# fp16 halves in place of fp32r halves in the three-term products of a fused attention and FFN kernel

**Trace summary.** How to read it: one execution, slowest core, us unless ns; L and a number is a source line. 1 busy time by engine, 2 the same in 40 slices (tenths; PEclk the granted TensorE clock), 3 DMA queues, 4 the chain that set the end, 5 groups by cost and what they waited for, 6 DMA issues and landing times.

```text
span 507.1 us, 14045 instructions
## 1 busy us (share of the span) xinstructions
PE 471.6 (93%) x4990; PEld 409.0 (81%) x4990; DVE 429.2 (85%) x865; ACT 402.6 (79%) x584; POOL 415.7 (82%) x929
## 2 busy tenths in 40 slices
PE   0367989999999999999999999999999999999997
PEld 0356768888888888888989888888898888888886
DVE  4989988889888888888989888888898888887685
ACT  1456988988888888888887888888888888888952
POOL 6554679899989989899997898989999899888651
PEclk9967999999999999999999999999999999999999
DMA  8211011222322113222222222222222221122100
GB/s 303 81 43 43 13 29 45 64 74 75 74 59 48 51 36 65 64 63 64 65 64 45 62 34 53 63 55 53 53 54 54 52 46 29 37 53 53 44 22 32
DMA packets 78276, 29.35 MB, mean 58 GB/s; under 512 B 67712, under 2 KB 77696, under 8 KB 78208
## 3 DMA queue, kind: packets, MB, share of 16 engines
q1 hardware_dynamic: 77920, 28.39, 22.2%
q10 hardware_dynamic: 288, 0.08, 0.1%
HBM read 7.49 MB, written 4.19 MB: 23 GB/s over the span
## 4 chain that ended last, share of the span: by engine, by line
PE 82%; DVE 1%; ACT 1%; issue 1%; POOL 1%; DVEq 0%; POOLq 0%
PE gt L348 12%; PE up L348 11%; PE bank_b L592 11%; PE gt L545 11%; PE bank_q L348 8%; PE bank_b L354 6%; PE gt L354 6%; PE scores L499 5%; PE gt L567 5%; PE bank_b L348 4%; PE gt L549 1%; PE up L499 1%; PE scores L348 0%; PE up L567 0%; ACT pv_t L1196 0%
## 5 line engine op out<-in xcount | busy, mean ns | idle before, releaser
L1318 ACT ACTIVATE probs<-scores 128x1024 f32<-128x1024 f32 (+1 forms) x101 | 102.5, 1015 | 3.4 <-PE scores L499 2.1
L1503 POOL TENSOR_SCALAR_AFFINE_SELECT probs<-probs 128x512 f32<-128x512 f32 x128 | 81.4, 638 | 3.0 <-ACT probs L1318 2.7
L1510 POOL TENSOR_SCALAR_AFFINE_SELECT probs<-probs 128x512 f32<-128x512 f32 x120 | 75.9, 634 | 3.7
L592 PE MATMUL bank_b<-probs,vals 128*32 128x128 f32 x1952 | 59.7, 274 | 0.4 <-DVE vals L928 0.3
L592 PEld LDWEIGHTS bank_b<-probs,vals 128*32 128x32 f32 x1952 | 51.4, 110 | 7.0 <-DVE vals L928 6.1
L1196 ACT ACTIVATE qk_stack<-bank_q 128x512 f16<-128x512 f32 x64 | 35.2, 597 | 21.8 <-DVE bank_q L907 21.8
L781 DVE TENSOR_TENSOR xT_lo<-gt,xT_hi 128x512 fp32r<-128x512 f32 (+1 forms) x34 | 22.3, 657 | 31.1 <-ACT xT_hi L1196 31.1
L545 PE MATMUL gt<-wdn_hi,hT_hi 128*128 128x256 f32 x160 | 47.8, 299 | 0.6 <-DVE hT_lo L833 0.6
L545 PE MATMUL gt<-wdn_hi,hT_lo 128*128 128x256 f32 x160 | 45.1, 282 | 0.0
L545 PE MATMUL gt<-wdn_lo,hT_hi 128*128 128x256 f32 x160 | 45.0, 281 | 0.0
L348 PE MATMUL up<-wgu_hi,xT_hi 128*128 128x352 f32 x124 | 43.2, 349 | 0.3 <-DVE h_grid L822 0.3
(11 more groups left out here) (219 smaller groups left out, 1650.9 us busy)
## 6 DMA issues: line engine op xcount, KB each, us to landing
out<-y SPq DMA_DIRECT2D x32, 128.0 KB, 2.0
x_all<-x SPq DMA_DIRECT2D x20, 128.0 KB, 2.0
x_all<-x SPq DMA_DIRECT2D x3, 512.0 KB, 4.0
x_all<-wproj SPq DMA_DIRECT2D x1, 768.0 KB, 6.7
dn_raw<-wd SPq DMA_DIRECT2D x1, 704.0 KB, 8.3
probs<-wg SPq DMA_DIRECT2D x1, 640.0 KB, 5.3
probs<-wu SPq DMA_DIRECT2D x1, 640.0 KB, 7.2
qk_slots<-qk_stack SPq DMA_TRANSPOSE x32, 3.7
```

The costliest lines, as they stand in the source:

```text
L592: done = e.matmul(pv_bank(i)[32 * n:32 * n + 32, grp * P:(grp + 1) * P], va, pr, start=part == 0, stop=part == 1 or final(i))
L1318: e.activation(probs[j % P_BUFS][:, grp, :, side(j), :], score_banks(j, grp)[:, :, :, side(j), :].rearrange("p b e h q -> p (b e) h q"), A ...
L1503: e.affine_select(out=own, in_=own, compare_op=ALU.is_ge, fill=0.0, base=0, pattern=[[0, GRP], [-1, P]], channel_multiplier=1).then_inc(s_ ...
L1510: e.affine_select(out=part, in_=part, compare_op=ALU.is_gt, fill=0.0, base=0, pattern=[[0, GRP], [1, P]], channel_multiplier=-1).then_inc( ...
```

**Old kernel.**

| | before |
|---|---|
| measured time, median of 3 | 507.41 us (507.39 to 507.47) |
| span of the profiled execution | 507.1 us |
| TensorE busy, share of the span | 471.6 us, 93% |
| VectorE | 429.2 us, 85% |
| ScalarE | 402.6 us, 79% |
| GpSimd | 415.7 us, 82% |
| chain that ended last: TensorE's share | 82% |
| one turn of the pipeline: the transposes of xn stand in the chain at 251.07 and again at 265.21 us | 14.14 us |

**Computes.**

```python
xn = layernorm(x)
q, k, v = l2norm(xn @ Wq.T), l2norm(xn @ Wk.T), xn @ Wv.T      # 16 heads of 16, causal window of 128, ALiBi
s = softmax(q @ k.T + bias) @ v @ Wo.T
fq = fp4_quant_dequant                                          # blocks of 16, E2M1 grid
gate, up = fq(xn) @ fq(w_gate).T, fq(xn) @ fq(w_up).T           # 704 hidden features
g = silu(fq(silu(gate) * up) @ fq(w_down).T)
out = x + s * g
```

**Change tried.** All hi and lo tiles, of weights and of activations, become fp16. So that small lo halves stay in fp16's range, the operands are multiplied by powers of two as they are split: x by 2^8, weights by 2^4, h and the attention output by 2^2. ScalarE's copies do it by their scale; VectorE's subtraction becomes a scalar_tensor_tensor (bank × scale − hi). The factors are divided out again in later instructions that already exist (the scale of Silu, the product y, floors of the norms and of the quantization scale). The instructions, their order and their semaphores stay.

```diff
-        wproj = [sb(f"wproj_{p}", [P, KT, 3 * D], F32R) for p in ("hi", "lo")]
-        wo = [sb(f"wo_{p}", [P, KT, D], F32R) for p in ("hi", "lo")]
-        wgu = [sb(f"wgu_{p}", [P, KT, 2 * FF], F32R) for p in ("hi", "lo")]
+        wproj = [sb(f"wproj_{p}", [P, KT, 3 * D], F16) for p in ("hi", "lo")]
+        wo = [sb(f"wo_{p}", [P, KT, D], F16) for p in ("hi", "lo")]
+        wgu = [sb(f"wgu_{p}", [P, KT, 2 * FF], F16) for p in ("hi", "lo")]
...
-        xT = [[sb(f"xT_{p}{i}", [P, 2 * KT, P], F32R) for p in ("hi", "lo")] for i in range(2)]
+        xT = [[sb(f"xT_{p}{i}", [P, 2 * KT, P], F16) for p in ("hi", "lo")] for i in range(2)]
...
-        hT = [sb(f"hT_{p}", [P, FT + KT, P], F32R) for p in ("hi", "lo")]
+        hT = [sb(f"hT_{p}", [P, FT + KT, P], F16) for p in ("hi", "lo")]
...
-                e.tensor_tensor(lo, bank_c[:, turn_cols(u)], hi.bitcast(F32), ALU.subtract).then_inc(s_lo_x, 1)
+                e.scalar_tensor_tensor(lo, bank_c[:, turn_cols(u)], X_UP, hi, ALU.mult, ALU.subtract).then_inc(s_lo_x, 1)
...
-                e.tensor_tensor(y[i % Y_BUFS][:], wo_out(i), ffn_gate[i % FG_BUFS][:], ALU.mult
+                e.scalar_tensor_tensor(y[i % Y_BUFS][:], wo_out(i), 1.0 / HW, ffn_gate[i % FG_BUFS][:], ALU.mult, ALU.mult
...
-                copy(flat(xT[u % 2][0][:, turn_parts(u), :]), bank_c[:, turn_cols(u)]).then_inc(s_hi_x, 1)
+                copy(flat(xT[u % 2][0][:, turn_parts(u), :]), bank_c[:, turn_cols(u)], X_UP).then_inc(s_hi_x, 1)
...
-                e.activation(gate_of(t), gt, ACT.Silu).then_inc(s_silu, 1)
+                e.activation(gate_of(t), gt, ACT.Silu, scale=1.0 / XW).then_inc(s_silu, 1)
```

More of the change, by code:

```diff
@@ L6 @@
 from concourse import mybir
-F32, F32R, F16, BF16, I32 = (mybir.dt.float32, mybir.dt.float32r, mybir.dt.float16, mybir.dt.bfloat16,
-                             mybir.dt.int32)
+F32, F16, BF16, I32 = mybir.dt.float32, mybir.dt.float16, mybir.dt.bfloat16, mybir.dt.int32
 ALU = mybir.AluOpType
@@ L28 @@
 LN_EPS, NORM_EPS, SCALE_MIN = 1e-5, 1e-6, 1e-12
+X_UP, W_UP, H_UP = 2.0**8, 2.0**4, 2.0**2
+XW, HW = X_UP * W_UP, H_UP * W_UP
 SQ_BASE, SQ_GAIN = 1.375 * 2**22, 2**22 / 6
@@ L67 @@
 W_AMAX, W_WIDE, W_RSCALE = range(1, 4)
-W_NORM, W_SQUARE, W_MAGIC, W_UP, W_GRID, W_Q = range(1, 7)
+W_NORM, W_SQUARE, W_MAGIC, W_RAISED, W_GRID, W_Q = range(1, 7)
 SEED, Y_SQ, ARG, LINEAR, QUAD, CUBIC, STEP, Z_SQ, Z_ARG, LAST_FACTOR, ROOT, RSTEPS = *range(1, 12), 11
@@ L83, in build @@
         ident = sb("ident", [P, P])
-        wproj = [sb(f"wproj_{p}", [P, KT, 3 * D], F32R) for p in ("hi", "lo")]
-        wo = [sb(f"wo_{p}", [P, KT, D], F32R) for p in ("hi", "lo")]
-        wgu = [sb(f"wgu_{p}", [P, KT, 2 * FF], F32R) for p in ("hi", "lo")]
-        wdn = [sb(f"wdn_{p}", [P, n, D], F32R) for p, n in (("hi", FT), ("lo", FT - 1))]
+        wproj = [sb(f"wproj_{p}", [P, KT, 3 * D], F16) for p in ("hi", "lo")]
+        wo = [sb(f"wo_{p}", [P, KT, D], F16) for p in ("hi", "lo")]
+        wgu = [sb(f"wgu_{p}", [P, KT, 2 * FF], F16) for p in ("hi", "lo")]
+        wdn = [sb(f"wdn_{p}", [P, n, D], F16) for p, n in (("hi", FT), ("lo", FT - 1))]
         keyfac = sb("keyfac", [P, 2, HEADS])
@@ L799, in wide_h @@
                 e.wait_ge(s_amax_h, t + 1)
-                e.tensor_scalar(wide, amax, -TIE / 6.0, -TIE * SCALE_MIN, ALU.mult, ALU.min).then_inc(h_chain(t), 1)
+                e.tensor_scalar(wide, amax, -TIE / 6.0, -TIE * SCALE_MIN * XW, ALU.mult, ALU.min).then_inc(h_chain(t), 1)
             def rscale_h(t):
@@ L832, in lo_h @@
                 hi, lo = (flat(z[:, 0:4, :]) for z in hT)
-                e.tensor_tensor(lo, bank_a, hi.bitcast(F32), ALU.subtract).then_inc(s_lo_h, 1)
+                e.scalar_tensor_tensor(lo, bank_a, H_UP / XW, hi, ALU.mult, ALU.subtract).then_inc(s_lo_h, 1)
             def lo_tail(g):
@@ L841, in lo_tail @@
                 hi, lo = (flat(z[:, tail_parts(g), :]) for z in hT)
-                e.tensor_tensor(lo, bank_b[:, tail_cols(g)], hi.bitcast(F32), ALU.subtract).then_inc(s_lo_tail, 1)
+                e.scalar_tensor_tensor(lo, bank_b[:, tail_cols(g)], H_UP / XW, hi, ALU.mult, ALU.subtract).then_inc(s_lo_tail, 1)
             def lo_att():
@@ L846, in lo_att @@
                 hi, lo = (flat(z[:]) for z in att_T)
-                e.tensor_tensor(lo, bank_q[:], hi.bitcast(F32), ALU.subtract).then_inc(s_lo_att, 1)
+                e.scalar_tensor_tensor(lo, bank_q[:], H_UP / XW, hi, ALU.mult, ALU.subtract).then_inc(s_lo_att, 1)
             def q_h_last():
@@ L957, in lo_wproj @@
                 e.wait_ge(s_hi_wproj, kt + 1)
-                e.tensor_tensor(wproj[1][:, kt, :], pr_rows[:, kt, :], wproj[0][:, kt, :].bitcast(F32), ALU.subtract
+                e.scalar_tensor_tensor(wproj[1][:, kt, :], pr_rows[:, kt, :], W_UP, wproj[0][:, kt, :], ALU.mult,
+                                       ALU.subtract
                                 ).then_inc(s_lo_wproj, 1)
@@ L963, in lo_wo @@
                 hi, lo = (flat(z[:]) for z in wo)
-                e.tensor_tensor(lo, flat(wo_raw), hi.bitcast(F32), ALU.subtract).then_inc(s_lo_wo, 1)
+                e.scalar_tensor_tensor(lo, flat(wo_raw), W_UP, hi, ALU.mult, ALU.subtract).then_inc(s_lo_wo, 1)
             def lo_wd(n):
@@ L970, in lo_wd @@
                 e.wait_ge(s_lo_wd, n)
-                e.tensor_tensor(lo, b[:, 0:D], hi.bitcast(F32), ALU.subtract)
+                e.scalar_tensor_tensor(lo, b[:, 0:D], W_UP, hi, ALU.mult, ALU.subtract)
                 both = wdn[0][P - TAIL:P, k0 + 1, :]
-                e.tensor_tensor(both, b[P - TAIL:P, D:2 * D], both.bitcast(F32), ALU.subtract).then_inc(s_lo_wd, 1)
+                e.scalar_tensor_tensor(both, b[P - TAIL:P, D:2 * D], W_UP, both, ALU.mult, ALU.subtract).then_inc(s_lo_wd, 1)
             def scales_w(n):
@@ L1002, in round_w @@
                 e.wait_ge(s_lot[i], W_SQUARE)
-                e.scalar_tensor_tensor(b, square, SQ_BASE, b, ALU.add, ALU.add).then_inc(s_lot[i], W_UP - W_SQUARE)
-                e.wait_ge(s_lot[i], W_UP)
+                e.scalar_tensor_tensor(b, square, SQ_BASE, b, ALU.add, ALU.add).then_inc(s_lot[i], W_RAISED - W_SQUARE)
+                e.wait_ge(s_lot[i], W_RAISED)
                 e.scalar_tensor_tensor(b, square, SQ_BASE, b, ALU.add, ALU.subtract).then_inc(s_lot[i], 1)
@@ L1194, in scalar_program, with copy @@
         def scalar_program(e):
-            def copy(out, src):
-                return e.activation(out, src, ACT.Copy)
+            def copy(out, src, up=1.0):
+                return e.activation(out, src, ACT.Copy, scale=up)
             def square_x(t):
@@ L1219, in hi_wproj @@
                     e.wait_ge(l_wproj, 16)
-                copy(wproj[0][:, kt, :], pr_rows[:, kt, :]).then_inc(s_hi_wproj, 1)
+                copy(wproj[0][:, kt, :], pr_rows[:, kt, :], W_UP).then_inc(s_hi_wproj, 1)
             def hi_wgu(n):
@@ L1225, in hi_wgu @@
                 e.wait_ge(s_tr_wgu, n + 1)
-                copy(wgu[0][:, kt, r0 * P:r1 * P], WGU_BANKS[n][:, 0:(r1 - r0) * P]).then_inc(s_hi_wgu, 1)
+                copy(wgu[0][:, kt, r0 * P:r1 * P], WGU_BANKS[n][:, 0:(r1 - r0) * P], W_UP).then_inc(s_hi_wgu, 1)
             def negative():
                 e.wait_ge(l_ident, 16)
-                e.activation(neg_ident, ident[:], ACT.Copy, scale=-1.0).then_inc(s_neg, 1)
+                e.activation(neg_ident, ident[:], ACT.Copy, scale=-1.0 / W_UP).then_inc(s_neg, 1)
             def lo_wgu(n):
@@ L1235, in lo_wgu @@
                 e.wait_ge(s_sub_wgu, n + 1)
-                copy(wgu[1][:, kt, r0 * P:r1 * P], WGU_BANKS[n][:, 0:(r1 - r0) * P]).then_inc(s_lo_wgu, 1)
+                copy(wgu[1][:, kt, r0 * P:r1 * P], WGU_BANKS[n][:, 0:(r1 - r0) * P], W_UP).then_inc(s_lo_wgu, 1)
             def scale_w(n):
@@ L1253, in hi_wd @@
                 e.wait_ge(s_tr_wd, n + 1)
-                copy(flat(wdn[0][:, k0:k0 + 2, :]), b).then_inc(s_hi_wd, 1)
+                copy(flat(wdn[0][:, k0:k0 + 2, :]), b, W_UP).then_inc(s_hi_wd, 1)
             def lo_wd(n):
@@ L1258, in lo_wd @@
                 e.wait_ge(s_sub_wd, n + 1)
-                copy(flat(wdn[1][:, k0:k0 + 2, :]), WD_BANKS[n]).then_inc(s_lo_wd, 1)
+                copy(flat(wdn[1][:, k0:k0 + 2, :]), WD_BANKS[n], W_UP).then_inc(s_lo_wd, 1)
             def hi_wo():
                 e.wait_ge(l_wo, 16)
-                copy(flat(wo[0][:]), flat(wo_raw)).then_inc(s_hi_wo, 1)
+                copy(flat(wo[0][:]), flat(wo_raw), W_UP).then_inc(s_hi_wo, 1)
             def hi_x(u):
@@ L1276, in hi_h @@
                     e.wait_ge(s_down_mm, g)
-                copy(flat(hT[0][:, 0:4, :]), bank_a).then_inc(s_hi_h, 1)
+                copy(flat(hT[0][:, 0:4, :]), bank_a, H_UP / XW).then_inc(s_hi_h, 1)
             def hi_tail(g):
@@ L1284, in hi_tail @@
                     e.wait_ge(s_wo_mm, g - 1)
-                copy(flat(hT[0][:, tail_parts(g), :]), bank_b[:, tail_cols(g)]).then_inc(s_hi_tail, 1)
```

(9 more changed lines are left out.)

**Estimate beforehand.** TensorE was taken to bound the steady part: about 0.63 us a turn over some 31 turns gives 19 to 20 us, less a quarter lost to GpSimd waits leaves about 15 us, so 492 us, range 481 to 505 us.

**Outcome.** Faster: a run takes 1.2% less time than it did.

The fp16 kernel takes 502.08 us (501.58 to 502.66, four runs) where the fp32r kernel took 507.44 us beside it: a ratio of 0.9884, with a 95% interval of 0.9866 to 0.9901. That is faster by 1.2%, a third of the 15 us that were forecast, and it lies inside the forecast range. The profiled execution spans 500.7 us.

A forecast was written before the change was run, and what follows sets the result against it.

The forecast's parts named there:

- The pace of the products: The 59 product matmuls of a turn: fp16 takes 110, 151 and 220 ns for 256, 352 and 512 columns.
- What TensorE saves in a turn: Product matmuls on TensorE: 10 ns less on 29, 11 ns on 24, 13 ns on 6, about 0.63 us a turn.
- The strongest counter-case of the prediction: TensorE, fp16 products between fp32 transposes: no faster pace, two more 0.1 us entries a turn, 513.6 us; chance of slower 0.07.
- What TensorE's saving is worth: GpSimd, 12.8 us of work below a 13.5 us turn, turns a quarter of the gain into waits, leaving about 15 us.
- The rest of the forecast gain: Whole kernel: about 15 us left of 19 to 20 us saved over some 31 turns.
- the halves themselves cost VectorE and ScalarE nothing: Splitting into halves on VectorE and ScalarE costs what it costs now, since inputs stay fp32 in PSUM.

**Why the prediction was right in its direction and wrong in its size.**

**The pace of the products: right.** The prediction took the fp16 pace from the score matmuls and had 110, 151 and 220 ns for 256, 352 and 512 columns. The fp16 kernel runs them at 109, 149 and 216 ns, against 120, 162 and 233 ns in fp32r. The Trainium skill, in "TensorE: Matmul & The Clock Gate", section "Back-to-back issue gap", gives columns/2.4 + 2.5 ns for a warm matmul by itself, which makes an estimate of 109, 149 and 216 ns. By that rule, the fp16 trace agrees, and the fp32r one lies 8 to 10% above it. For a stream of weight loads and matmuls the same section states about 131 ns at 512 columns; this kernel is such a stream and ran at 216 ns, so here the measurement decides.

**What TensorE saves in a turn: nearly right, and a little low.** The prediction had 0.63 us. In the fp16 kernel a regular turn of 14.00 us holds one wait, for the Silu of the FFN output. There two starts lie 0.74 us apart where the pace is 0.15 us, so the wait costs 0.59 us. TensorE's own work fell from 14.13 us, with no wait, to 14.00 − 0.59 = 13.41 us. That is 0.72 us less, and the paces alone give 0.73 us (11 ns on 29 matmuls, 13 ns on 24 and 17 ns on 6). The strongest counter-case of the prediction was that fp16 products between fp32 transposes would each pay an entry into another type. The timelines of TensorE, first of the fp32r kernel and then of the fp16 kernel, give the stretch from the first transpose of a turn to the first product of probabilities by values:

```profile
335.42 0.38 PE L354 MATMUL gt<-ident,xn 128*128 128x128 f32 x2
...
336.50 1.96 PE L592 MATMUL bank_b<-probs,vals 128*32 128x128 f32 x64
```

```profile
331.64 0.38 PE L357 MATMUL gt<-ident,xn 128*128 128x128 f32 x2
...
332.74 1.95 PE L595 MATMUL bank_b<-probs,vals 128*32 128x128 f32 x64
```

It took 1.08 us before and 1.10 us after. So such seams cost next to nothing more than they did.

**What TensorE's saving is worth: wrong, and this is the step that failed.** The prediction said that GpSimd, with 12.8 us of work, stood below the new turn of 13.5 us and would turn about a quarter of the gain into waits. Four fifths of it were lost in the steady part: 0.14 of 0.72 us arrived. The main cause is that GpSimd's in-order program, with its meetings with VectorE, takes 14.0 us a turn whatever TensorE does, only 0.14 us less than TensorE's old turn. That the 502 us still lie in the forecast range is due to the range's width and not to the mechanism. The runs show the cause from both sides (each ratio is to the fp32r kernel timed beside the run, which took 507.44 us beside the fp16 kernel and 508.4 us beside the others):

| kernel | time, us | ratio | turn, us |
|---|---|---|---|
| fp32r | 507.44 | 1 | 14.12 |
| fp32r, two of GpSimd's masks on a quarter of the data | 508.07 | 0.9995 | 14.12 |
| fp32r, four product matmuls of a turn left out | 502.24 | 0.9883 | 13.99 |
| fp16 | 502.08 | 0.9884 | 13.98 |
| fp16, the same four matmuls left out | 501.77 | 0.9880 | 14.02 |
| fp16, the two masks on a quarter of the data | 492.87 | 0.9712 | 13.73 |

Taking 0.65 us a turn more from TensorE in the fp16 kernel changed nothing. Taking work from TensorE without any fp16 gave the same 502 us. Only taking work from GpSimd gave more, 9.2 us, and it gave nothing as long as the products were in fp32r. GpSimd is not the limit quite by itself: one of its masks made 0.114 us shorter brought the turn down by 0.015 us only, because the operation behind it was then held longer beside one of VectorE's.

**Why the busy time misled.** The 12.8 us were busy time (127.08 of 140 us), and the rest was read as room. It was not room. In the fp16 kernel GpSimd is idle for 280 − 252.09 = 27.9 us from 160 to 440 us, and only 1.9 us of that is a listed wait for another engine. The other 26.0 us, 1.3 us a turn, stand between dependent small operations, 0.07 to 0.08 us each time. The kernel before had the same: 27.8 us of idle time and one wait of 1.9 us. So an engine that idled for 9% of the time was full, and its waits, one more query to the trace before, would have shown it: in a regular turn GpSimd waited for nobody. All the listed waits of GpSimd from 160 to 440 us (us in total, times, longest), first of the fp32r kernel, then of the fp16 kernel:

```profile
POOL h_q L1538 <- DVE h_grid L822: 1.9, 1, 1.9
```

```profile
POOL h_q L1542 <- DVE h_grid L825: 1.9, 1, 1.9
```

The 14.0 us themselves could not be read there, as the same sum of busy time and hand-overs gives the whole turn of 14.13 us. GpSimd's idle time is 1.40 us a turn before and 1.39 us after. What fell is its busy time, from 12.72 to 12.59 us, and 0.12 us of that is in three small operations in a row, which VectorE's instructions overlap. The groups of GpSimd from 160 to 440 us, first of the fp32r kernel, then of the fp16 kernel:

```profile
L1571 POOL TENSOR_SCALAR rsq<-ss 128x33 int32<-128x33 int32 x20 | 8.5, 423 | 1.7
...
L1574 POOL TENSOR_TENSOR newton<-rsq 128x33 f32<-128x33 f32 x20 | 7.8, 388 | 1.7
...
L1558 POOL TENSOR_SCALAR ss<-ss 128x32 f32<-128x32 f32 x20 | 6.3, 316 | 0.0
```

```profile
L1562 POOL TENSOR_SCALAR ss<-ss 128x32 f32<-128x32 f32 x20 | 9.3, 468 | 0.0
...
L1575 POOL TENSOR_SCALAR rsq<-ss 128x33 int32<-128x33 int32 x20 | 5.9, 294 | 1.6
...
L1578 POOL TENSOR_TENSOR newton<-rsq 128x33 f32<-128x33 f32 x20 | 5.0, 248 | 1.7
```

While TensorE set the turn, the last 0.12 us of GpSimd's slack showed as longer operations and not as a wait. Full means here that a gain on TensorE might have brought nothing; how much it would bring needed a run.

**The rest of the forecast gain.** With the masks light, fp16 was worth 508.07 − 492.87 = 15.2 us, as much as the forecast had for the kernel as it stood. That is in part chance, since even then only 0.39 of the 0.72 us a turn arrived: the turn rests at 13.73 us, above TensorE's own 13.41 us. The chain of that kernel is shared by VectorE (23%), ScalarE (21%) and GpSimd (15%). Which link of that chain would have to give way was not tried. That the halves themselves cost VectorE and ScalarE nothing was right: the split of x took 657 ns on VectorE in both kernels, with fp32r and with fp16 output and with one more factor in the instruction. VectorE's busy time did rise by 0.13 us a turn, but in an operation that the change does not touch: it took 0.41 us before and 0.53 us after, where it meets another operation of GpSimd.

**What to carry to other kernels.**

Before pricing a gain on the engine that bounds a kernel, find for every other engine the sum of its busy time and the idle time in which it waits for no other engine. In an in-order program of small dependent operations the second part is not small (1.3 us in 14.0 us here). An engine whose sum fills the turn has no room that can be counted on, even at 91% busy. How much shorter its turn can be does not stand in that sum, since operations can be stretched beside another engine. A cheap test tells: leave out a few matmuls of the old type. Here that took 0.71 us a turn off TensorE and brought the turn from 14.12 to 13.99 us, so the next engine had to be made lighter first.

**What the runs showed of the hardware.**

An fp32r product and an fp16 one differ in pace, at the full granted clock and with 128 × 128 weights: 120 against 109 ns for 256 columns, 162 against 149 ns for 352, 233 against 216 ns for 512. The prediction had taken that from the score matmuls, with no row for it with full weights.

GpSimd's small operations have no fixed time. One on 128 × 44 elements took 406 ns on average in the fp16 kernel and 499 ns when the mask before it was made 114 ns shorter, because it then met VectorE's tensor_tensor with two SBUF inputs earlier, and it ended 0.21 to 0.22 us after that one both times. It can go the other way. In the fp16 kernel with two masks on a quarter of the data, that operation of VectorE took 0.80 us in every second turn, where it otherwise takes 0.36 us: it began 0.11 us after a GpSimd mask and ended 0.28 us after it. The next mask, which began before VectorE was done, took 0.82 us in place of 0.64 us. VectorE first, then GpSimd:

```profile
324.08 0.80 DVE L767 TENSOR_TENSOR xq<-xn,x_rscale 128x256 f32<-128x256 f32 x1
```

```profile
323.97 0.63 POOL L1515 TENSOR_SCALAR_AFFINE_SELECT probs<-probs 128x512 f32<-128x512 f32 x1
324.55 0.82 POOL L1507 TENSOR_SCALAR_AFFINE_SELECT probs<-probs 128x512 f32<-128x512 f32 x1
```

The Trainium skill states in "GPSIMD Engine Reference", section "Key points", that GpSimd shares its SBUF interfaces with VectorE and contends with VectorE's instructions that have two SBUF inputs. The traces agree. This also makes small savings on GpSimd uncertain: of 0.114 us taken from a mask, 0.015 us reached the turn, and the whole kernel's 501.48 us can't be told from 502.08 us.

With the Silu of the FFN output made a plain copy, its table load of 1.28 us moved behind that copy and two more operations of ScalarE, to the next Silu. The number of loads stayed the same, and the kernel took 24 us longer (526.00 against 502.08 us). Of the two places, the one between the score exponentials and the FFN output cost less.
